# Attention softmax divided before its transposes instead of after the weighted sum, and the LSTM's h turned by plain matmuls

### What does this kernel compute?

```
def _expert(x, p):
    ...
    q, k, v = (heads(q), heads(k), heads(v))
    attn = jax.nn.softmax(jnp.einsum('bhqd,bhkd->bhqk', q, k) * SCALE, axis=-1)
    o = jnp.einsum('bhqk,bhkd->bhqd', attn, v).transpose(0, 2, 1, 3).reshape(h.shape)
    h = o @ aow + aob
    hf = _lstm_dir(h, wif, whf, bf)
    hb = _lstm_dir(h[:, ::-1], wibk, whbk, bbk)[:, ::-1]
    ...
def step(carry, xt):
    h, c = carry
    zg = xt @ Wi + h @ Wh + b
    i, f, g, o = jnp.split(zg, 4, axis=-1)
    c = jax.nn.sigmoid(f) * c + jax.nn.sigmoid(i) * jnp.tanh(g)
    h = jax.nn.sigmoid(o) * jnp.tanh(c)
```

### What was edited?

The division moves ahead of the transposes. After the exponential VectorE sums each row of 49 and takes the reciprocal of the 16 sums of a partition, and GpSimd multiplies the probabilities in place. The matmuls with ones go. What is left behind the weighing is a copy from PSUM. Transposes and weighing of a pair come two slots later instead of one, with three buffers of probabilities and four sets of counters. On ScalarE the exponential of pair u now stands ahead of the copy of the second turned half of pair u-2. The o projections move to the last slot of a chunk, v to the third. In the LSTM each of the two 128-column transposes of h becomes two 64-column float32 matmuls with the identity as moving operand.

```diff
@@ -110,8 +110,8 @@
 ROUTE_STEPS = "logits bias max shift exp sum recip weight turned kept0 kept1"
 ENC_STEPS = "w1 relu w2 bias square var sqrt recip norm affine"
 
-PAIR_STEPS = "scores max shift exp turn0 turned0 turn1 turned1"
-SUM_STEPS = "pv recip norm"
+PAIR_STEPS = "scores max shift exp total recip scaled turn0 turned0 turn1 turned1"
+SUM_STEPS = "pv kept"
...
@@ -129,7 +129,7 @@
 
 def slot_projections(c, p):
 
-    name, of = (("q", c + 1), ("k", c + 1), ("o", c - 1), ("v", c + 1))[p]
+    name, of = (("q", c + 1), ("k", c + 1), ("v", c + 1), ("o", c - 1))[p]
     return [(name, m, of) for m in (0, 1)] if 0 <= of < NCH else []
...
@@ -141,6 +141,9 @@
 V_PROJECTIONS = [x for x in PROJECTIONS if x[0] == "v"]
 V_KEPT = {x: n + 1 for n, x in enumerate(V_PROJECTIONS)}
 SCORE_SLOTS = PAIRS * NCH
+LAG = 2
+PROBS = LAG + 1
+SETS = 4
...
@@ -302,14 +305,14 @@
 
 
 
-        (kz1, prob0, prob1, pt0, pt1, rec0, rec1, vodd, mx0, mx1, ot0, ot1), att_end = carve(
-            memory, 0, 4 * CH, NH * TP, NH * TP, NH * T, NH * T, 4 * T, 4 * T, BC * 8 * 32, NH, NH, 2 * CH, 2 * CH)
+        (kz1, prob0, prob1, prob2, pt0, pt1, vodd, mx0, mx1, tot0, tot1, ot0, ot1), att_end = carve(
+            memory, 0, 4 * CH, NH * TP, NH * TP, NH * TP, NH * T, NH * T, BC * 8 * 32, NH, NH, NH, NH, 2 * CH, 2 * CH)
         assert att_end <= 4 * N
         (qs0, qs1, kz0), _ = carve(dec_sb, 0, 2 * CH + 16, 2 * CH + 16, 4 * CH)
         kz = [v.rearrange("p (m b o t) -> p m b o t", m=2, b=BC, o=2) for v in (kz0, kz1)]
-        prob = [v.rearrange("p (h t) -> p h t", h=NH) for v in (prob0, prob1)]
+        prob = [v.rearrange("p (h t) -> p h t", h=NH) for v in (prob0, prob1, prob2)]
         probT = [v.rearrange("p (h bt) -> p h bt", h=8) for v in (pt0, pt1)]
-        rec = [rec0, rec1]
+        tot = [tot0, tot1]
         mx = [mx0, mx1]
         vb = [v.rearrange("p (b h c) -> p b h c", b=BC, h=8) for v in (vbd[:, :], vodd)]
         qs = (qs0, qs1)
...
@@ -564,20 +567,20 @@
                     last.then_inc(st.sem, 1)
 
                 def turn_probs(u, half):
-                    st = pr[u % 2]
-                    pe.wait_ge(st.sem, st.after(half_slots, ("exp", "turned0")[half], u // 2))
+                    st = pr[u % SETS]
+                    pe.wait_ge(st.sem, st.after(part_slots, ("scaled", "turned0")[half], u // SETS))
                     for i in range(4):
                         hp = 4 * half + i
                         last = pe.transpose(ps[:, 4, i * P:(i + 1) * P],
-                                            prob[u % 2][:, 2 * hp:2 * hp + 2, :].rearrange("p h t -> p (h t)"), ident)
+                                            prob[u % PROBS][:, 2 * hp:2 * hp + 2, :].rearrange("p h t -> p (h t)"), ident)
                     last.then_inc(st.sem, 1)
 
                 def weigh(u):
                     c, p, st = u // PAIRS, u % PAIRS, su[u % 2]
-                    pe.wait_ge(pr[u % 2].sem, pr[u % 2].after(half_slots, "turned1", u // 2))
+                    pe.wait_ge(pr[u % SETS].sem, pr[u % SETS].after(part_slots, "turned1", u // SETS))
                     if u:
                         before = su[(u - 1) % 2]
-                        pe.wait_ge(before.sem, before.after(half_slots, "norm", (u - 1) // 2))
+                        pe.wait_ge(before.sem, before.after(half_slots, "kept", (u - 1) // 2))
                     if p == 0:
                         pe.wait_ge(proj_kept, e * ALL_KEPT + KEPT["v", 1, c])
                         pe.wait_ge(v_kept, e * len(V_KEPT) + V_KEPT["v", 1, c])
@@ -585,11 +588,8 @@
                         for h in (0, 1):
                             for r in range(4):
                                 at = m * 2 * T + h * T
-                                mm(ps[32 * r:32 * r + 32, 5, at:at + T], vb[c % 2][:, 2 * p + h, 4 * m + r, :],
-                                   probT[u % 2][:, 2 * r + m, h * T:(h + 1) * T])
-                    for r in range(4):
-                        last = mm(ps[32 * r:32 * r + 32, 5, 4 * T:8 * T], const["onesbd"],
-                                  probT[u % 2][:, 2 * r:2 * r + 2, :])
+                                last = mm(ps[32 * r:32 * r + 32, 5, at:at + T], vb[c % 2][:, 2 * p + h, 4 * m + r, :],
+                                          probT[u % 2][:, 2 * r + m, h * T:(h + 1) * T])
                     last.then_inc(st.sem, 1)
 
                 pe.wait_ge(en[7].sem, en[7].after(e, "sqrt"))
@@ -599,20 +599,21 @@
                     pe.wait_ge(en[c].sem, en[c].after(e, "sqrt"))
                 for u in range(SCORE_SLOTS):
                     beside = slot_projections(u // PAIRS, u % PAIRS)
-                    if u:
-                        turn_probs(u - 1, 0)
+                    if u >= LAG:
+                        turn_probs(u - LAG, 0)
                     scores(u)
                     for x in beside[:1]:
                         project(*x)
-                    if u:
-                        turn_probs(u - 1, 1)
+                    if u >= LAG:
+                        turn_probs(u - LAG, 1)
                     for x in beside[1:]:
                         project(*x)
-                    if u:
-                        weigh(u - 1)
-                turn_probs(SCORE_SLOTS - 1, 0)
-                turn_probs(SCORE_SLOTS - 1, 1)
-                weigh(SCORE_SLOTS - 1)
+                    if u >= LAG:
+                        weigh(u - LAG)
+                for u in range(SCORE_SLOTS - LAG, SCORE_SLOTS):
+                    turn_probs(u, 0)
+                    turn_probs(u, 1)
+                    weigh(u)
 
                 for b in range(4):
                     last = mm(ps[:, b, :], avg_bf[:, 0:P], avg_bf.unsqueeze(1).broadcast_to([P, 2, 2 * P]))
...
@@ -650,7 +651,9 @@
                     def turn_h():
                         pe.wait_ge(h_new, e * T + t + 1)
                         for k in (0, 1):
-                            turned = pe.transpose(ps[:, 4, k * P:(k + 1) * P], hstep[:, k * P:(k + 1) * P], ident)
+                            for h in (0, 1):
+                                at = k * P + 64 * h
+                                turned = mm(ps[64 * h:64 * h + 64, 4, k * P:(k + 1) * P], hstep[:, at:at + 64], ident)
                         turned.then_inc(h_turned, 1)
 
                     if last_step:
...
@@ -865,35 +868,36 @@
                     normalise(c)
 
 
-                half_slots = e * (SCORE_SLOTS // 2)
+                half_slots, part_slots = e * (SCORE_SLOTS // 2), e * (SCORE_SLOTS // SETS)
 
                 def v_keep(m, c):
 
                     dve.wait_ge(proj_run, e * len(PROJECTIONS) + (AT["v", m, c] + 1))
                     v_places(c, m, 0, V.tensor_copy).then_inc(v_kept, 1)
 
-                def finish_pair(u):
+                def keep_pair(u):
                     c, p, st = u // PAIRS, u % PAIRS, su[u % 2]
                     dve.wait_ge(st.sem, st.after(half_slots, "pv", u // 2))
-                    V.reciprocal(rec[u % 2], ps[:, 5, 4 * T:8 * T]).then_inc(st.sem, 1)
-                    dve.wait_ge(st.sem, st.after(half_slots, "recip", u // 2))
                     o = ot[c % 2].rearrange("p (m n) -> p m n", m=2)[:, :, 2 * p * T:2 * (p + 1) * T]
-                    V.tensor_tensor(o, ps[:, 5, 0:4 * T].rearrange("p (m n) -> p m n", m=2),
-                                    rec[u % 2].rearrange("p (m n) -> p m n", m=2), ALU.mult).then_inc(st.sem, 1)
+                    V.tensor_copy(o, ps[:, 5, 0:4 * T].rearrange("p (m n) -> p m n", m=2)).then_inc(st.sem, 1)
 
                 def slot(u):
-                    st = pr[u % 2]
+                    st = pr[u % SETS]
                     beside = [x[1:] for x in slot_projections(u // PAIRS, u % PAIRS) if x[0] == "v"]
-                    if u >= 2:
-                        finish_pair(u - 2)
                     mx4 = mx[u % 2].rearrange("p (r g) -> p r g", r=4)
-                    dve.wait_ge(st.sem, st.after(half_slots, "scores", u // 2))
+                    dve.wait_ge(st.sem, st.after(part_slots, "scores", u // SETS))
                     V.tensor_reduce(mx4, scores4(), AX.X, ALU.max).then_inc(st.sem, 1)
+                    dve.wait_ge(st.sem, st.after(part_slots, "max", u // SETS))
+                    V.tensor_tensor(prob[u % PROBS][:, :, 0:T].rearrange("p (r g) t -> p r g t", r=4), scores4(),
+                                    mx4.unsqueeze(3).broadcast_to([P, 4, 4, T]), ALU.subtract).then_inc(st.sem, 1)
+                    if u > LAG:
+                        keep_pair(u - LAG - 1)
                     for x in beside[:1]:
                         v_keep(*x)
-                    dve.wait_ge(st.sem, st.after(half_slots, "max", u // 2))
-                    V.tensor_tensor(prob[u % 2][:, :, 0:T].rearrange("p (r g) t -> p r g t", r=4), scores4(),
-                                    mx4.unsqueeze(3).broadcast_to([P, 4, 4, T]), ALU.subtract).then_inc(st.sem, 1)
```

(61 more changed lines are left out.)

### What did one profiled run look like?

How to read it: one execution, slowest core, us unless ns; L and a number is a source line. 1 busy time by engine, 2 the same in 40 slices (tenths; PEclk the granted TensorE clock), 3 DMA queues, 4 the chain that set the end, 5 groups by cost and what they waited for, 6 DMA issues and landing times.

```text
span 3353.4 us, 59279 instructions
## 1 busy us (share of the span) xinstructions
PE 3116.5 (93%) x22704; PEld 1671.3 (50%) x22704; DVE 1838.7 (55%) x2669; ACT 1427.5 (43%) x2752; POOL 312.7 (9%) x841
## 2 busy tenths in 40 slices
PE   8539999999998999999999999999999998999996
PEld 4225653333795553333696553333497563333396
DVE  3675764444366774444356774444455775444445
ACT  2636542222466552222356653222356653222354
POOL 0010001111100001111100001111200000111100
PEclk9759999999998999999999999999999999999998
DMA  3001000000001001000001001000001000000000
GB/s 142 0 7 51 3 30 14 0 0 0 1 1 58 3 2 42 0 0 0 0 1 57 2 3 42 0 0 0 0 1 58 2 2 25 0 0 0 0 1 20
DMA packets 6881, 47.49 MB, mean 14 GB/s; under 512 B 672, under 2 KB 1320, under 8 KB 5032
## 3 DMA queue, kind: packets, MB, share of 16 engines
q1 hardware_dynamic: 6696, 44.85, 3.4%
HBM read 43.24 MB, written 1.61 MB: 13 GB/s over the span
## 4 chain that ended last, share of the span: by engine, by line
PE 86%; DVE 7%; ACT 5%; issue 1%; DMA 0%; POOL 0%; SPq 0%; POOLq 0%; DVEq 0%; ACTq 0%
PE ps L385 80%; PE ps L571 4%; DVE memory L724 2%; PE ps L653 2%; DVE memory L878 1%; DVE memory L729 1%; ACT memory L1049 0%; ACT memory L1188 0%; ACT hidden L1121 0%; DVE memory L895 0%; DVE memory L891 0%; ACT L1043 0%; ACT memory L1043 0%; ACT memory L1144 0%; DMA mixed<-in_patches 0%
## 5 line engine op out<-in xcount | busy, mean ns | idle before, releaser
L385 PE MATMUL ps<-lstm_sb,hidden 128*64 128x512 f32 x6272 | 1389.1, 595 | 6.7 <-POOL hidden L1320 6.7
L385 PEld LDWEIGHTS ps<-lstm_sb,hidden 128*64 128x64 f32 x6272 | 433.0, 136 | 824.9 <-issue 750.2
L1210 ACT ACTIVATE hidden<-ps 128x512 f32<-128x512 f32 x196 | 117.0, 597 | 729.6 <-PE ps L385 729.6
L936 DVE TENSOR_TENSOR cell<-cell,hidden 128x256 f32<-128x256 f32 x196 | 83.3, 425 | 342.7 <-ACT hidden L1210 342.7
L878 DVE RECIPROCAL memory<-ps 128x196 f32<-128x196 f32 x128 | 176.9, 1382 | 149.6 <-PE ps L385 148.8
L924 DVE COPY ps<-bias 128x1024 f32<-128x1024 f32 x200 | 243.1, 1217 | 0.0
L385 PE MATMUL ps<-lstm_sb_rounded,hidden_rounded 128*128 128x392 f32 x768 | 230.1, 348 | 2.2 <-ACT memory L1043 2.2
L385 PE MATMUL ps<-hidden,enc_sb 128*128 128x392 f32 x512 | 200.6, 520 | 15.9 <-ACT vbd L1167 12.8
L938 DVE TENSOR_TENSOR hidden<-hidden 128x256 f32<-128x256 f32 x196 | 83.3, 425 | 211.1 <-ACT hidden L1212 211.1
L385 PE MATMUL ps<-mixed_rounded,hidden_rounded 128*128 128x392 f32 x576 | 176.5, 372 | 22.7 <-DVE memory_rounded L976 17.9
L1314 POOL COPY memory<-hidden 128x128 f32 (+1 forms) x196 | 80.8, 412 | 1210.3 <-DVE hidden L949 1210.3
(11 more groups left out here) (254 smaller groups left out, 4409.6 us busy)
## 6 DMA issues: line engine op xcount, KB each, us to landing
lstm_sb<-in_lstmw SPq DMA_DIRECT2D x4, 4096.0 KB, 12.8
dec_sb<-in_decw SPq DMA_DIRECT2D x4, 1926.5 KB, 7.0
memory<-in_patches SPq DMA_DIRECT2D x4, 1568.0 KB, 14.9
enc_sb<-in_encw SPq DMA_DIRECT2D x4, 1416.0 KB, 10.8
mixed<-in_patches SPq DMA_DIRECT2D x4, 784.0 KB, 16.0
bias<-in_lstmb SPq DMA_DIRECT2D x4, 512.0 KB, 13.5
out<-acc SPq DMA_DIRECT2D x1, 1568.0 KB, 5.1
lstm_sb<-in_tokw SPq DMA_DIRECT2D x1, 676.5 KB
```

The costliest lines, as they stand in the source:

```text
L385: return pe.matmul(o, l, r, start=start, stop=stop, **kw)
L936: V.tensor_tensor(cell[:, :], cell[:, :], gate[:, DF:2 * DF], ALU.mult).then_inc(c_new, 1)
L1210: A(gate[:, 0:2 * DF], ps[:, 2 * par, :], ACT.Sigmoid).then_inc(gates, 1)
```

### How fast was the old version?

| | before |
|---|---|
| median of 3 runs | 3354.88 us (3352.18 to 3356.29) |
| profiled execution, own time | 3356.21 us |
| its span | 3353.4 us |
| PE (TensorE matmul) busy | 3116.5 us (93%) |
| DVE (VectorE) busy | 1838.7 us (55%) |
| ACT (ScalarE) busy | 1427.5 us (43%) |
| POOL (GpSimd) busy | 312.7 us (9%) |
| mean granted TensorE clock | 0.95 of full speed |
| chain that ended last, PE share | 86% |
| reciprocal of the row sums, DVE line 878, x128 | 1382 ns each |
| its multiply, DVE line 881 | 362 ns each |
| maximum of the scores, DVE line 891 | 963 ns each |
| subtraction of it, DVE line 895 | 976 ns each |
| exponential, ACT line 1188 | 874 ns each |
| copy of a turned half, ACT line 1175, x256 | 497 ns each |

### What was expected?

TensorE, busy 93% of the span, was taken to bound both stages. The 38 us from the matmuls with ones came back through ScalarE's order (a chunk even), expert ends and LSTM added nothing: 3355 us, range 3325 to 3380.

### Did it help?

About level: a run takes 0.31% more time than it did.

The changed kernel took 3365.24 us (median of 7 runs, 3358.62 to 3368.28) against 3354.88 us before. The ratio is 1.0031, 95% interval 1.0019 to 1.0043: slower by 0.3%.

What follows compares the result with a forecast made beforehand.

Steps and rivals of the forecast that it cites:

- The matmuls with ones give 0.3 us a slot, 38 us: In attention, dropping the matmuls with ones could free 0.3 us of TensorE time a slot, 128 times, 38 us.
- The new order gives it back in the middle of an expert: ScalarE's exponential ahead of the copy delays weighing: q and o slots -0.1 us, k +0.5, v -0.3, a chunk even.
- The last slots of an expert get nothing: Idle slots at an expert's end stay bound by the same chain, now draining two pairs; given no change.
- The LSTM gives nothing, within 12 us either way: Turning h by four 64-column matmuls: no net change, within 0.06 us a step over 196 steps, 12 us either way.
- GpSimd's multiply lies inside the two slots of lag: In attention, GpSimd's multiply of the probabilities was to take some 1.86 us, well inside two slots.

### Why was the prediction right, and where it was short?

The forecast was 3355 us, 3325 to 3380, with faster, equal and slower about equally likely. The kernel took 3365.24 us against 3354.88 (ratio 1.0031, 1.0019 to 1.0043).

The main cause is an order on ScalarE. The changed kernel takes the exponential of pair u ahead of the copy of the second turned half of pair u-2, and the weighing needs that copy. PE's waits for the copy rose from 13.4 to 74.5 us. With only the copy put first again the changed kernel took 3308.75 us, 56.5 less; the same order put into the kernel before cost 126 us (3481.85 against 3355.62).

Put on one after the other, the parts of the change weigh so: from the kernel before (3355.62 us beside these runs) the LSTM part alone gains 14.9 us (3340.76), the attention part with the copy first 32.0 more (3308.75), and the exponential ahead of the copy costs 56.5 (3365.24).

A slot, the work on one pair of images, is called below by the projection that it carries (q, k, v or o); four make a chunk, and the last slots of an expert carry none.

Point by point:

- **The matmuls with ones give 0.3 us a slot, 38 us: about right, and only seen in the time once the wait is gone.** From the start of the weighing to the next transposes it was 0.83 us before and 0.49 after. In q and o slots the changed kernel took 5.10 and 5.17 us, with the copy first 4.87, against 5.17 and 5.20 before; a chunk took 20.67 us with the copy first against 21.92, 0.31 us a slot. The whole attention part with the copy first was worth 32.0 us; the ones were not taken out by themselves.
- **The new order gives it back in the middle of an expert: right.** The forecast was q and o slots of 5.1 us, k 5.7, v 0.3 less, a chunk even. The trace shows q 5.10, o 5.17, k 5.73 and v 5.94 (before 6.31), a chunk 21.94 us against 21.92. The maximum, the subtraction, the exponential and the copy, added from the end of the scores, gave the length of a q slot, and in a k slot the two evacuations ahead of the exponential; the sum of PE's work did not.
- **The last slots of an expert get nothing: this step failed.** It was said that the same chain bounds them before and after. Before, the copy stood ahead of the exponential and did not belong to that chain; behind it, PE idled 2.45 to 2.7 us before a weighing, in slots without a projection to fill the time: 8.9 us in all at the end of the second expert, where before it idled 2.7 us for the copy and 2.7 for the exponential. From the maximum of the 29th slot to the clearing of h for the LSTM the four experts took 18.5 us more than before; nothing was foreseen, and it alone is more than the measured 10.4. With the copy first in these last four slots alone the kernel took 3350.3 us, 14.9 less, and was faster than before (0.9986, 0.9974 to 0.9997). Some 3 of the 18.5 us go with the clock: the kernel before ended its fourth expert in 23.1 us with 3.4 us at half clock, and the other three in 26.1 us each with 13.
- **The LSTM gives nothing, within 12 us either way: right for its steps, short over the kernel.** A step was forecast as unchanged within 0.06 us; it fell by 0.03 to 0.04, since the turn holds PE 0.12 us longer but the stretch behind it is 0.15 us shorter (6.87 against 7.02). Alone, in the kernel before, it gave 14.9 us, of which 7.9 are in the steps. Of the rest, 4.4 us lie behind the LSTMs (848.4 to 844.0 us over the four experts), where the granted clock was at half for 6.8 us instead of 10.2 each time, and 2.9 in the last slots of attention and the start of the LSTM, with the clock at half for less time too. Why was not tested. In the changed kernel the steps were 6.4 us shorter over the four LSTMs and the stretches behind them 3.2 (845.2), so that part of the gain is in it as well, though there the clock was at half for 6.8 us behind two LSTMs and for 10.2 behind the other two.
- **GpSimd's multiply lies inside the two slots of lag: right.** It took 1.52 us, less than the 1.86 us taken from another GpSimd operation of that size; with 16 elements in its place the kernel took 3366.25 us against 3365.24. PE waited for it 2.1 us in the whole span. The Trainium skill, in SBUF — State Buffer, section "Who interferes with whom", says that a VectorE instruction with two SBUF inputs contends with a GpSimd instruction that reads SBUF, and so does one in a two-port mode. It says of a reduction that on Trainium2 it never contends. The trace agrees for VectorE's maximum, a reduction that reads PSUM: it ran beside the multiply 114 times of 128 and took 970 ns then, and 969 with the short multiply in its place. The row sum, which reads SBUF, never ran beside it (970 ns with either), so no run here shows the rule for it.

So errors of opposite sign left the forecast 10 us from the time, and that it came so near is in part luck. The two profiled spans differ by 12.9 us (3366.3 against 3353.4): 18.5 more at the ends of the experts, 6.4 less in the LSTM's steps, and 0.8 more in everything else. The 0.8 is a sum of 4.6 more from the clearing of h to its first copy, 3.2 less behind the LSTMs, 3.4 less in attention ahead of the 29th maximum, and 2.8 more ahead of the first expert's attention, which the change doesn't touch (PE's wait there for the patches' DMA was 15.8 us against 12.9).

### What carries over to other kernels?

When work leaves the bounding engine, follow the last release of each wait through the in-order queues of the helpers: here an exponential moved ahead of a 0.49 us copy cost 56.5 us, more than the 32.0 that the attention part gained without it. Price the stretches at the end of a loop apart from its middle: a chain that projections hide in the middle shows in full where there are none. If a rewrite shifts work from the bound engine and the time does not fall, look first at what that engine now waits for, with its count and its length, before blaming the new work.

### What did the runs show of the hardware that was not expected?

- In the LSTM two 128-column transposes in transpose mode were slower in place than four 64-column float32 matmuls with the identity, between 64-column matmuls: 7.39 against 7.35 us a step on average, 7.9 us over the kernel's steps, and 14.9 us over the kernel with the stretches that ran at a higher clock. The Trainium skill, in Perfetto Trace Analysis, section "Transposes", asks for transpose instead of a standard matmul; here the measurement went the other way. The time before the next turn fell by 0.15 us, as if changing from 64-column tiles to the full array and back had a price; that reading was not tested by itself.
- The granted clock fell to half (1.2 of 2.4 GHz) in the last slots of every expert, where PE waits in each slot, and a 32-matmul weighing took 0.88 us instead of 0.56. It did so before the change as well, over the same 20 us with the same mean of 0.74, so it explains little of the difference between the two kernels: of the ends of the four experts, 43.2 us were at half clock before and 61.4 after. What it costs can be read in the kernel before: the end of its fourth expert, with 3.4 us at half clock, took 23.1 us, and the same work of the other three, with 13 us at half clock, 26.1.
- Behind each of the four LSTMs the granted clock was at half for 10.2 us before and for 6.8 us with h alone turned by plain matmuls, for the same work. The changed kernel, with the same turns, had 6.8 us behind two and 10.2 behind two, so the turns by themselves don't settle it, and the cause is open.
